# Four-sublayer transformer stack: a round's distance between making the low halves and using them, in two stages

### Which function is being tuned?

```
x = x + ln(attention0(ln(x)))     # bf16 weights, causal, 16 heads of 32
x = x + ln(ffn0(ln(x)))           # FP4 weights with scales, silu(gate)*up, down, RMS norm
x = x + ln(attention1(ln(x)))     # f32 weights
x = x + ln(experts(ln(x)))        # 64 experts, top 4, capacity 128, and 2 shared ones

# of attention1 and experts, what the third stage below computes:
y      = merged_heads @ Wo + bo
x3     = x2 + ln(y)
xn     = ln(x3)
logits = xn @ Wr + router_bias
```

### What does the change do?

In `project_unpack`, GpSimd makes the product of part p+1 before the low half of part p, ScalarE makes the high half of part c-1 in round c instead of that of part c, and the factors of the down weights have a tile of their own. In `merge_route`, turning and logits take part i-3 in round i instead of i-2, over eleven rounds instead of ten; `xn` has three buffers, and `xf` takes the place of the staged weight.

```diff
         factor = a.sb("factor", [P, 2 * gw], F32)
+        factor_down = a.sb("factor_down", [P, (NB + NR) * 2 * dw], F32)
         sign = a.sb("sign", [P, KD, gw], I32)
...
 
-        factor_main = factor[:, 0:NB * 2 * dw].rearrange("p (b o) -> p b o", b=NB)
-        factor_rest = factor[:, NB * 2 * dw:(NB + NR) * 2 * dw].rearrange("p (t o) -> p t o", t=NR)
+        factor_main = factor_down[:, 0:NB * 2 * dw].rearrange("p (b o) -> p b o", b=NB)
+        factor_rest = factor_down[:, NB * 2 * dw:(NB + NR) * 2 * dw].rearrange("p (t o) -> p t o", t=NR)
 
...
                     pool.wait_ge(s_sc, part + 1)
+                    after(pool, s_wl, part - 1)
                     if part % 2 == 0:
...
                     scaled(part)
-                    low(part)
+                    if part >= 1:
+                        low(part - 1)
+                low(NCH - 1)
                 pool.wait_ge(s_wl, NCH)
...
                     q = part // 2
+                    after(act, s_wf, part - 1)
                     if part % 2 == 0:
...
                             root(c + 1)
-                        if m == 4:
-                            high(c)
-                            if c + 1 < NCH:
-                                factors(c + 1)
+                        if m == 2 and c + 1 < NCH:
+                            factors(c + 1)
+                        if m == 3 and c >= 1:
+                            high(c - 1)
                     if c + 1 < NCH:
                         turned(c + 1)
+                high(NCH - 1)
 
...
         xr = a.sb("xr", [P, 2, TPC, D], F32)
-        xf = a.sb("xf", [P, TPC, D], F32)
-        xn = a.sb("xn", [P, 2, TPC, 2, D], F16)
+        xf = wst
+        xn = a.sb("xn", [P, 3, TPC, 2, D], F16)
         xT = a.sb("xT", [P, 2, 2, KD, CH], F16)
...
         s_x3 = [a.sem(f"x3_{u}") for u in range(2)]
-        s_xn = [a.sem(f"xn{u}") for u in range(2)]
+        s_xn = [a.sem(f"xn{u}") for u in range(3)]
         s_xt = [a.sem(f"xt{u}") for u in range(2)]
...
                 sp.dma_start(RS[TOP:HEADS, LAST:N].rearrange("h (t n) -> h t n", n=SUMW), rc[:, :]).then_inc(s_rd, 16)
-                for i in range(NCH + 2):
+                for i in range(NCH + 3):
                     if valid(i + 2):
                         heads_in(i + 2)
-                    c = i - 2
+                    c = i - 3
                     if valid(c):
...
                         sp.dma_start(XN[c * CH:(c + 1) * CH, :].rearrange("(t p) w -> p t w", p=P),
-                                     xn[:, c % 2, :, :, :].rearrange("p t a d -> p t (a d)")).then_inc(s_xn[c % 2], 16)
+                                     xn[:, c % 3, :, :, :].rearrange("p t a d -> p t (a d)")).then_inc(s_xn[c % 3], 16)
                     if valid(i + 1):
...
                     sp.wait_ge(s_x3[u], 16 * NCH // 2)
-                    sp.wait_ge(s_xn[u], 16 * NCH // 2)
                     sp.wait_ge(s_xt[u], 16 * NCH // 2)
+                for u in range(3):
+                    sp.wait_ge(s_xn[u], 16 * ((NCH - u + 2) // 3))
 
...
                             last = nc.tensor.transpose(pT[:, b % 2, k * CH + t * P:k * CH + (t + 1) * P],
-                                                       xn[:, c % 2, t, p, (2 * kk + k) * P:(2 * kk + k + 1) * P],
+                                                       xn[:, c % 3, t, p, (2 * kk + k) * P:(2 * kk + k + 1) * P],
                                                        ident16[:, :])
...
                 pe.wait_ge(s_wlo, KD)
-                for i in range(NCH + 2):
+                for i in range(NCH + 3):
                     for t in range(TPC):
...
                             product(i, t)
-                        if valid(i - 2):
-                            turn(i - 2, t)
-                    if valid(i - 2):
+                        if valid(i - 3):
+                            turn(i - 3, t)
+                    if valid(i - 3):
                         for t in range(TPC):
-                            logits(i - 2, t)
+                            logits(i - 3, t)
 
...
                     act.wait_ge(s_rs2, 2 * (c + 1))
+                    if c == 0:
+                        act.wait_ge(s_wlo, KD)
                     after(act, s_lo2, c * TPC)
-                    after(act, s_xn[c % 2], 16 * (c // 2))
-                    after(act, s_pT, (c - 1) * BANKS)
+                    after(act, s_xn[c % 3], 16 * (c // 3))
+                    after(act, s_pT, (c - 2) * BANKS)
                     for k in range(TPC):
...
                     act.wait_ge(s_xf, c * TPC + k + 1)
-                    nc.scalar.activation(xn[:, c % 2, k, 0, :], xf[:, k, :], ACT.Copy).then_inc(s_hi2, 1)
+                    nc.scalar.activation(xn[:, c % 3, k, 0, :], xf[:, k, :], ACT.Copy).then_inc(s_hi2, 1)
 
...
                 nc.scalar.activation(Wr[0][:, :, :], wrst[:, :, :], ACT.Copy, scale=WS).then_inc(s_whi, 1)
-                for i in range(NCH + 2):
+                for i in range(NCH + 3):
                     for k in range(KD):
...
                             high(i + 1, k)
-                        if valid(i - 2):
-                            turned(i - 2, k)
+                        if valid(i - 3):
+                            turned(i - 3, k)
                     if valid(i):
...
                 dve.wait_ge(s_const, 32)
-                for i in range(NCH + 2):
+                for i in range(NCH + 3):
                     for t in range(TPC):
...
                         scale(i - 1, s_xf, s_sd2, sd2, rs2, tmp2, off2, s_rs2)
-                    c = i - 2
+                    c = i - 3
                     if valid(c):
...
                 low(0)
-                for i in range(NCH + 2):
+                for i in range(NCH + 3):
                     if valid(i + 1):
...
                             pool.wait_ge(s_hi2, c * TPC + k + 1)
-                            nc.gpsimd.tensor_tensor(xn[:, c % 2, k, 1, :], xf[:, k, :], xn[:, c % 2, k, 0, :],
+                            nc.gpsimd.tensor_tensor(xn[:, c % 3, k, 1, :], xf[:, k, :], xn[:, c % 3, k, 0, :],
                                                     ALU.subtract).then_inc(s_lo2, 1)
```

### What did one profiled run look like?

The page is one execution under the profiler, slowest core; times in us unless marked ns, Lnnn a source line. Parts: engine busy times, 40 slices in busy tenths (PEclk is TensorE's granted clock), DMA queues, the critical chain, the costliest instruction groups (busy, mean ns, idle before and its releaser), DMA issues. The chain is left out here.

```text
span 3377.9 us, 52319 instructions
## 1 busy us (share of the span) xinstructions
PE 2824.1 (84%) x16767; PEld 1300.7 (39%) x16808; DVE 2027.9 (60%) x4130; ACT 1446.2 (43%) x2105; POOL 922.7 (27%) x1108
## 2 busy tenths in 40 slices
PE   4768888858999999299979999998554899999898
PEld 2323333324444444144423333332222345665333
DVE  5658888844544443334256666664655576776786
ACT  3526666642222231143325555555455215765232
POOL 2421212212333332143411111111454002221762
PEclk8869999989999999599979999999777899999899
DMA  4221111220112100323233322322874205987642
GB/s 141 80 58 46 42 49 41 49 73 26 41 53 57 38 13 13 152 76 113 93 88 69 74 64 70 73 64 58 229 233 167 109 38 184 325 301 254 219 138 100
DMA packets 236779, 347.21 MB, mean 103 GB/s; under 512 B 97512, under 2 KB 131944, under 8 KB 228049
## 3 DMA queue, kind: packets, MB, share of 16 engines
q1 hardware_dynamic: 220256, 307.60, 29.3%
q0 software_dynamic: 15360, 30.26, 3.0%
q10 hardware_dynamic: 1008, 7.34, 0.6%
HBM read 242.78 MB, written 122.16 MB: 108 GB/s over the span
## 5 line engine op out<-in xcount | busy, mean ns | idle before, releaser
L792 DVE TENSOR_REDUCE b_mx<-b_pS 128x1 f32<-128x512 f32 (+3 forms) x1536 | 788.7, 553 | 275.5 <-PE b_pS L675 206.4
L757 ACT ACTIVATE b_pt<-b_pA 128x1024 bf16<-128x1024 f32 (+7 forms) x768 | 580.4, 808 | 528.9 <-PE b_pA L697 522.5
L675 PE MATMUL b_pS<-b_ks,b_qs 96*128 96x512 bf16 (+7 forms) x1536 | 490.0, 342 | 112.2 <-DVE b_mx L792 64.4
L654 POOL TENSOR_SCALAR_AFFINE_SELECT b_pt<-b_pt 128x256 bf16<-128x256 bf16 (+1 forms) x512 | 202.8, 408 | 966.3 <-ACT b_pt L757 966.1
L711 PE MATMUL b_pO<-b_pt,b_vt 128*33 128x512 f32 (+7 forms) x2304 | 384.8, 441 | 0.2
L697 PE MATMUL b_pA<-b_qs,b_ks 97*128 97x512 f16 (+7 forms) x1536 | 373.5, 329 | 3.6 <-ACT b_pt L757 3.5
L2195 PE MATMUL m_pG<-m_xT,we 128*128 128x512 f16 x1536 | 344.9, 381 | 7.9 <-DMA m_xT<-xnt 7.9
L1283 PE MATMUL d_pG<-d_xT,Wg 128*128 128x512 bf16 x1382 | 310.3, 381 | 23.0 <-DVE d_xT L1445 21.3
L675 PEld LDWEIGHTS b_pS<-b_ks,b_qs 96*128 96x128 bf16 (+1 forms) x1536 | 148.7, 97 | 460.4 <-DVE b_mx L792 338.9
L1295 PE MATMUL d_pY<-Wd,d_hT 128*128 128x512 f16 x1056 | 232.8, 379 | 5.1 <-POOL d_hT L1376 5.1
L679 PE MATMUL b_pS<-identb,mask_qk 128*128 128x128 bf16 x1024 | 230.7, 226 | 0.0
(11 more groups left out here) (283 smaller groups left out, 3869.7 us busy)
## 6 DMA issues: line engine op xcount, KB each, us to landing
qk<-a_qk SPq DMA_DIRECT2D x24, 1024.0 KB, 4.1
b_qs<-qk SPq DMA_DIRECT2D x128, 128.0 KB, 2.7
b_ks<-qk SPq DMA_DIRECT2D x128, 128.0 KB, 3.0
ot<-b_ot SPq DMA_DIRECT2D x128, 128.0 KB
m_ws<-in_L_ffn_Wg SPq DMA_DIRECT2D x64, 256.0 KB, 4.4
m_ws<-in_L_ffn_Wu SPq DMA_DIRECT2D x64, 256.0 KB, 4.6
m_ws<-in_L_ffn_Wd SPq DMA_DIRECT2D x64, 256.0 KB, 5.6
yb<-m_ye SPq DMA_DIRECT2D x64, 256.0 KB, 3.8
```

Of the source, the lines that this page charges most:

```text
L654: nc.gpsimd.affine_select(out=diag, in_=diag, compare_op=ALU.is_ge, fill=0.0, base=0, pattern=[[0, 2], [1, P]], channel_multiplier=-1).the ...
L675: last = nc.tensor.matmul(pS[:, slot, 0:w], qs[u][0:KR, a, i * P:(i + 1) * P], ks[u][0:KR, a, half * CH:half * CH + w], start=True, stop=n ...
L757: nc.scalar.activation(pt[:, n % RINGP, :, 0:w], pA[:, n % 2, :, 0:w], ACT.Exp, scale=scale).then_inc(s_exp, 1)
L792: nc.vector.tensor_reduce(mx[:, half, a, i:i + 1], pS[:, (u * USES + idx) % 2, 0:w], AX.X, ALU.max).then_inc(s_mx, 1)
```

### How long did it take before?

| | us |
|---|---|
| median of three executions | 3377.35 |
| lowest, highest | 3374.3, 3382.55 |
| the profiled execution, its time | 3379.56 |
| the profiled execution, its span | 3377.9 |
| PE busy in the span | 2824.1 (84%) |
| DVE busy | 2027.9 (60%) |
| ACT busy | 1446.2 (43%) |
| POOL busy | 922.7 (27%) |
| granted clock of TensorE, mean | 0.930 |

### Did it help?

The kernel now needs 1.3% less time.

| | before | after |
|---|---|---|
| median of four executions, us | 3378.61 | 3333.78 |
| lowest, highest, us | 3374.3, 3382.55 | 3331.3, 3336.83 |
| the profiled execution's span, us | 3377.9 | 3334.2 |

The ratio after to before is 0.987, 95% interval 0.9858 to 0.9882: 40 to 48 us less of 3378.6.

What follows compares the result with a forecast made beforehand. The projection-to-logits round was taken to be held by order, TensorE waiting for GpSimd's low halves, with no engine full. Sum: 3377 - 39 (six rounds) + 3 (eleventh round) - 2 (first projection) = 3339, said as 3340 us; range 3320 to 3360.

Steps and rivals of the forecast that it cites:

- the wait goes, and the products run on: Projection-to-logits stage: TensorE's 12.8 us wait at the first turning goes, since the halves turned are a whole round old.
- 23.5 us for the new round: Projection-to-logits stage: the steady round was to fall from 30.05 to 23.5 us, not winning all 12.8 us.
- a floor of 21.9 us of transfers: Projection-to-logits stage: the transfers alone need 0.73 x 30 = 21.9 us of a round.
- the order on ScalarE: Projection-to-logits stage: ScalarE still finishes the normalisation before it copies the turned banks; no separate size given.
- 6 rounds of 6.5 us: Projection-to-logits stage: rounds 2 to 7 have products behind a turning, together 39 us won.
- ScalarE's copy of bank 0: Projection-to-logits stage: TensorE needs bank 0 back before it turns bank 2; no separate size given.
- The eleventh round: End of the projection-to-logits stage: copies and logits of one more part, about 3 us lost.
- The first projection: First projection: ScalarE's wait for GpSimd's product in the first part goes, end halves come later; about 2 us won in all.
- its loop through VectorE's variance: First projection's steady round: ScalarE's 8.65 us wait for VectorE's variance and TensorE's 6.85 us wait for the copy stay.
- The 36 us of the later stage: Projection-to-logits stage: 39 us won by six rounds, 3 us lost by the eleventh.
- transfers that keep the round at 30 us: Projection-to-logits stage: next part's loads, issued behind the low halves' stores, land too late; 3388 us, chance of slower 0.03.

### Why was the prediction right, and which terms were off?

The kernel fell from 3378.6 to 3333.8 us, 44.8 us, where 3340 with 3320 to 3360 was said.

**The main cause: three of a round's four products stood behind a wait that was not theirs.** In each round of the projection-to-logits stage TensorE's list was product 0, turning 0, product 1, and so on, and turning 0 waited 12.8 us for GpSimd's low halves of a part two rounds back. VectorE waited 68.6 us in the stage for products, and everything later in the round followed. With the change the round (the mean over parts 3 to 7, from one store of `x3` to the next) went from 30.4 to 23.7 us. The prediction had this step: the wait goes, and the products run on. Where it looked only to a longer distance between halves and turning, the place in the list is enough: with nothing changed but all four products set ahead of the four turnings, still of the part two rounds back and with two buffers, the kernel took 3333.5 us, as fast as the change in full. The three buffers without the longer distance gave a ratio of 1.0004 to before. The Trainium skill, page "PSUM — Partial Sum Buffer", section "Engine vs sequencer instructions", says that matmuls start and complete in program order; the trace agrees: not one product passes the waiting turning.

**The size.** The prediction took 23.5 us for the new round; the trace shows 23.75 us between two turnings of bank 2. It named a floor of 21.9 us of transfers and the order on ScalarE, but no sum led from them to 23.5, so that the number came so near is in part luck. From first to last product the stage shrank by 40.5 us where 6 rounds of 6.5 us made 39.

**Why 12.8 us of wait gave only 6.3 us of round** (30.05 to 23.75 us, from turning to turning). The four turnings of a part go through two PSUM buffers in turn. The prediction said that TensorE would need ScalarE's copy of bank 0, made after the normalisation, before it turns bank 2. That is what is seen: 6.2 us of wait there, then product 3. It is one of two loops of about one length. The other goes through VectorE, which waits up to 3.2 us in a round for the loads of the next part. With the loads of the reciprocals left out after the first two parts, and so 1 of 6.75 MB per round, the steady round stayed at 23.8 us; with the products put first in the changed kernel it was 23.4 us, the same as in a run of the later stage's change alone; with both it was 22.2 us. The prediction's picture of transfers as a floor was half of it: no run came down to 21.9 us, and the loads bind only once the order on TensorE does not.

**The eleventh round.** About 3 us lost was said; from the last product to the next stage's first work it is 48.4 us against 46.5, so 1.9 us lost.

**The first projection.** It was said that the steady round keeps its loop through VectorE's variance, and that about 2 us come from the first part. The waits in the steady round are unchanged, 8.65 and 6.85 us. In the first part ScalarE no longer waits 9.06 us for GpSimd's product, and its copies for the next part start at 42.0 instead of 52.1 us:

```profile
47.17 2.55 ACT L1088 ACTIVATE Wg<-a_wf_gu 128x2816 f16<-128x2816 f32 x1 [9.06 <-POOL a_wf_gu L1041]
...
52.06 1.94 ACT L1071 ACTIVATE a_xT<-a_pT 128x1024 bf16<-128x1024 bf16 x2
...
61.39 0.30 ACT L1066 ACTIVATE a_sd<-a_vb,eps_col 128x4 bf16<-128x4 bf16 x1 [3.22 <-DVE a_vb L964]
```

that is before, and this after:

```profile
42.01 1.93 ACT L1075 ACTIVATE a_xT<-a_pT 128x1024 bf16<-128x1024 bf16 x2
55.60 0.30 ACT L1070 ACTIVATE a_sd<-a_vb,eps_col 128x4 bf16<-128x4 bf16 x1 [7.32 <-DVE a_vb L965]
```

The stage runs 5.8 us ahead at that square root (61.39 to 55.60), and 2.9 us ahead in the last round (160.33 to 157.41). Most of what was lost of the lead went in the round right behind that square root, which takes 19.2 us from one store of the values to the next where it took 16.8. This part was not timed by itself, but the profiles of all eight kernels agree on it. The four kernels with the old first projection write their last values at 179.0 to 180.8 us and start the first attention on TensorE at 201.3 to 202.8 us; the four with the new one do so at 176.9 to 178.8 and 198.4 to 200.1 us. By the means that is 2 and 2.8 us won, where about 2 was said. In the time of the kernel it does not stand out: the later stage's change alone took 3336.6 us, 3 us more than both, with overlapping intervals.

**The term that was off: the later stage.** The sum said 38 us for the two stages (39 and 2 won, 3 lost), and measured are 40 to 48 us. The 36 us of the later stage were too few: it gave 38.6 us in this pair of profiles, and 42.9 us against the kernel with the third buffer alone, which took 264.4 us for the stage at the same total time as before. With 2 to 3 us of the first projection that is 41 to 46 us. The stages whose code is the same add to the spread. From the first attention's first work to the changed stage's first product the two profiles differ by 6.1 us, 2175.9 and 2169.8, and the four other kernels that leave no loads out lie between, at 2171.7 to 2172.1. The last stage took 739.1 us before and 743.6 after, and 734.8 to 738.8 in those four. Single executions of one kernel spread over 4 to 16 us, and what makes them differ was not tried. What would have gone the other way, transfers that keep the round at 30 us for a kernel of 3388 us (a number given without a sum), did not come: VectorE waited for them at most 3.2 us in a round.

### What carries over to other kernels?

Where an engine's list mixes work that others wait for with work whose operand is made last, look at what stands behind the waiting instruction. Here moving it behind the products in the same round gave what a longer pipeline with a third buffer gave, and it costs no memory and no extra round: try the order first. A removed wait is worth only the distance to the next loop, and when two loops are nearly as long, taking away either shows next to nothing until both are gone.

### What did the runs show of the hardware?

**VectorE beside GpSimd.** The same multiplication of 128x512 f32 tiles took 0.67 to 0.68 us at least in every kernel; its median over the stage was 0.77 us before and 1.43 us after, where the tighter round lays it beside GpSimd's subtractions. The changed kernel, VectorE:

```profile
2513.41 0.68 DVE L1797 SCALAR_TENSOR_TENSOR c_y<-c_pY,c_bo 128x512 f32<-128x512 f32 x1
2514.12 0.69 DVE L1800 BATCH_NORM_STATS2 c_st<-c_y 128x6 f32<-128x512 f32 x1
2514.74 1.43 DVE L1789 TENSOR_TENSOR c_at<-c_at,c_rb 128x512 f32<-128x512 f32 x1
```

Of these three only the one with both operands in SBUF is stretched; the addition that reads PSUM and the statistics of one operand keep their 0.7 us. GpSimd pays too: its subtraction that starts at 2512.90 us takes 1.60 us where the median is 1.16. VectorE's work in a round is 20.8 us (from 2484.39 to 2508.13) where the kernel before has 18.8 in a round of 30. In the first projection it is seen whole: an addition of 128x4 elements, which takes 0.17 us at 7.14 us with nothing beside it, starts inside GpSimd's product and ends with it (112.31 + 3.22 = 115.53, 109.97 + 5.54 = 115.51):

```profile
109.97 5.54 POOL L1043 TENSOR_TENSOR a_wf_gu<-a_bits_gu,a_factor 128x2816 f32<-128x2816 f16 x1 [4.44 <-DVE a_bits_gu L1007]
...
112.31 3.22 DVE L99 TENSOR_TENSOR a_tmp<-a_st 128x4 f32<-128x4 f32 x1
```

The Trainium skill, page "SBUF — State Buffer", section "Who interferes with whom", states this rule: a VectorE instruction with two SBUF inputs contends with a GpSimd instruction that reads SBUF, and the port pair that they share is an exclusive lock. The trace agrees: the small addition ends within 0.02 us of GpSimd's product.

**TensorE's clock after the new wait.** Behind the 6.2 us of idle, product 3 runs at the lower level, and the next round's first products at the full one. The changed kernel's windows (length, busy us, granted clock, DMA share, GB/s):

```profile
2490.50:2494.00 3.50, 3.50 (x12) 1.26 (x10) 3.46 (x5) 2.31 (x3) 3.50 (x4) 0.50 0.69 230
2498.40:2507.20 8.80, 8.80 (x57) 4.30 (x53) 8.59 (x20) 3.82 (x8) 5.50 (x4) 1.00 1.05 290
```

0.50 is 1.2 GHz and 1.00 is 2.4 GHz. Product 3 takes 4.9 us (2490.51 to 2495.38) where product 0 of the next round takes 2.75 us (2498.38 to 2501.13). So the one product that still stands behind a wait costs about 2 us more for it, in one of the two loops of the round. The kernel before paid about as much: its product 1, behind the 12.8 us of idle, took 4.5 us (2490.68 to 2495.18), at a granted clock of 0.50 from 2490 to 2494 us. So the clock is no part of what the change won.
